# Third layer of a four-layer graph network: the dot's first product moved from VectorE to ScalarE, one tile ahead

### What does this kernel compute?

```python
sj = xs[idx_j]                                  # (e, 128)
vj = xv[idx_j]                                  # (e, 128, 3)
o0a = sj * Y0
o0b = jnp.einsum('efi,ei->ef', vj, Yv) / np.sqrt(3.0)      # the dot
ova = sj[:, :, None] * Yv[:, None, :]                       # the outer product
ovb = vj * Y0
W = (h @ Wf2 + bf2) * rcut_ij[:, None]
m_s = s2 * W[:, :2 * F]                         # s2 = o0a, o0b
m_v = v2 * W[:, 2 * F:4 * F, None]              # v2 = ova, ovb
agg = jax.ops.segment_sum(messages, idx_i, num_segments=n)
```

### Which lines change?

VectorE's first instruction of each message, `v_x * Y_x`, goes. ScalarE makes that product into `l2_first`, a pair of new buffers, for tile t+1 between the outer product and the high part of tile t; that of tile 0 stands ahead of the loop. VectorE waits for it at the head of the message and reads it in the second product.

```diff
+        l2_first = u(2304, 2, F)
...
+                def first_product(t):
+
+                    act.wait_ge(sem("l2_g_ps"), t + 1)
+                    act.activation(l2_first[:, t % 2], l2_bank(t)[:, F:2 * F], ACT.Copy,
+                                   scale=Yv[:, bass.ds(t, 1), 0]).then_inc(sem("l2_first"), 1)
+
...
                         outer(t, j % 2, not (start and j < 2))
+                        if t + 1 < T:
+                            first_product(t + 1)
                         high(t, j % 2, not (start and j < 2))
...
+                first_product(0)
                 group(0, 0, True, False)
...
-                    ts(m[:, 1], x[:, 1], y[:, 0:1], None, ALU.mult).then_inc(sem("l2_dot"), 1)
+                    dve.wait_ge(sem("l2_first"), t + 1)
                     dve.wait_ge(sem(f"in_filter{t % 4}"), 16 * (t // 4 + 1))
                     tt(m[:, 0:9:8], x[:, 0:1].to_broadcast([P, 2, F]), w[:, 0:3:2], ALU.mult).then_inc(sem("l2_sW"), 1)
-                    dve.wait_ge(sem("l2_dot"), t * 3 + 1)
-                    stt(m[:, 1], x[:, 2], y[:, 1:2], m[:, 1], ALU.mult, ALU.add).then_inc(sem("l2_dot"), 1)
+                    stt(m[:, 1], x[:, 2], y[:, 1:2], l2_first[:, q], ALU.mult, ALU.add).then_inc(sem("l2_dot"), 1)
```

More of the change, by code:

```diff
@@ L1567, in message @@
                         dve.wait_ge(sem("l2_lo"), t - 1)
-                    ts(m[:, 1], x[:, 1], y[:, 0:1], None, ALU.mult).then_inc(sem("l2_dot"), 1)
+                    dve.wait_ge(sem("l2_first"), t + 1)
                     dve.wait_ge(sem(f"in_filter{t % 4}"), 16 * (t // 4 + 1))
                     tt(m[:, 0:9:8], x[:, 0:1].to_broadcast([P, 2, F]), w[:, 0:3:2], ALU.mult).then_inc(sem("l2_sW"), 1)
-                    dve.wait_ge(sem("l2_dot"), t * 3 + 1)
-                    stt(m[:, 1], x[:, 2], y[:, 1:2], m[:, 1], ALU.mult, ALU.add).then_inc(sem("l2_dot"), 1)
+                    stt(m[:, 1], x[:, 2], y[:, 1:2], l2_first[:, q], ALU.mult, ALU.add).then_inc(sem("l2_dot"), 1)
                     tt(m[:, 5:8], x[:, 1:4], w[:, 3:4].to_broadcast([P, 3, F]), ALU.mult)
-                    dve.wait_ge(sem("l2_dot"), t * 3 + 2)
+                    dve.wait_ge(sem("l2_dot"), t * 2 + 1)
                     stt(m[:, 1], x[:, 3], y[:, 2:3], m[:, 1], ALU.mult, ALU.add).then_inc(sem("l2_dot"), 1)
-                    dve.wait_ge(sem("l2_dot"), t * 3 + 3)
+                    dve.wait_ge(sem("l2_dot"), t * 2 + 2)
                     tt(m[:, 1], m[:, 1], w[:, 1], ALU.mult).then_inc(sem("l2_msg"), 1)
```

### What does the profiler show before the change?

One profiled execution on the slowest core, in us unless ns is written; L12 is line 12 of the kernel. 1 busy time (PEld: TensorE's weight loads), 2 busy tenths in 40 slices (PEclk: granted clock), 3 DMA queues, 4 the chain that ended last, 5 costly groups with the idle time before them and its releaser, 6 DMA issues.

```text
span 999.5 us, 13605 instructions
## 1 busy us (share of the span) xinstructions
PE 927.5 (93%) x5060; PEld 722.7 (72%) x5060; DVE 663.2 (66%) x1440; ACT 446.8 (45%) x793; POOL 190.6 (19%) x141
## 2 busy tenths in 40 slices
PE   4899998999997899999997699999999999999995
PEld 3666777777775677777765368888888888888852
DVE  8788775567677699999998645545554555444424
ACT  6434232455554677777664233343333333333321
POOL 1000002233444166666660000000000000000000
PEclk9969798899998999999999799999999999999998
DMA  7112122100001333453322200000000000030000
GB/s 275 43 50 91 56 82 92 35 4 2 4 2 45 102 118 125 127 201 122 114 81 64 83 12 22 11 11 11 11 11 11 11 11 11 11 137 1 1 1 21
DMA packets 26600, 55.58 MB, mean 56 GB/s; under 512 B 4302, under 2 KB 4834, under 8 KB 25382
## 3 DMA queue, kind: packets, MB, share of 16 engines
q1 hardware_dynamic: 26534, 54.71, 16.2%
HBM read 37.38 MB, written 17.32 MB: 55 GB/s over the span
## 4 chain that ended last, share of the span: by engine, by line
PE 82%; DVE 14%; ACT 2%; issue 1%; DMA 0%; DVEq 0%; SPq 0%; ACTq 0%
PE PS L780 16%; PE PS L781 15%; PE PS L1107 12%; PE PS L1124 6%; PE PS L1123 6%; PE PS L1122 6%; DVE MSG L1581 2%; PE PS L845 2%; PE PS L923 2%; PE PS L774 2%; PE PS L858 1%; PE PS L1109 1%; PE PS L1110 1%; PE PS L930 1%; PE PS L859 1%; PE PS L860 1%
## 5 line engine op out<-in xcount | busy, mean ns | idle before, releaser
L780 PE MATMUL PS<-MSG,EN 128*128 128x512 f32 x512 | 203.9, 398 | 8.2 <-DVE MSG L1581 7.4
L781 PE MATMUL PS<-MSG,EN 128*128 128x512 f32 x512 | 199.8, 390 | 0.0
L780 PEld LDWEIGHTS PS<-MSG,EN 128*128 128x128 f32 x512 | 96.1, 188 | 42.0 <-DVE MSG L1581 21.3
L735 ACT ACTIVATE MSG<-U 128x512 fp32r<-128x512 f32 x64 | 40.4, 632 | 156.0 <-DVE U L1684 156.0
L781 PEld LDWEIGHTS PS<-MSG,EN 128*128 128x128 f32 x512 | 96.2, 188 | 19.2 <-issue 0.2
L1679 DVE TENSOR_TENSOR HT<-U,HT 128x512 fp32r<-128x512 f32 x64 | 44.3, 692 | 97.8 <-ACT U L738 97.8
L1122 PE MATMUL PS<-W2S,HT 128*128 128x512 f32 x256 | 99.6, 389 | 0.0
L1123 PE MATMUL PS<-W2S,HT 128*128 128x512 f32 x256 | 99.6, 389 | 0.0
L1124 PE MATMUL PS<-W2S,HT 128*128 128x512 f32 x256 | 99.6, 389 | 0.0
L1679 DVE TENSOR_TENSOR MSG<-U,MSG 128x512 fp32r<-128x512 f32 x64 | 44.3, 692 | 82.5 <-ACT U L738 82.5
L471 POOL TENSOR_SCALAR ST<-src_row,node_col 128x512 fp32r<-128x512 uint8 x32 | 49.7, 1566 | 239.7 <-PE PS L930 165.8
(11 more groups left out here) (300 smaller groups left out, 1835.2 us busy)
## 6 DMA issues: line engine op xcount, KB each, us to landing
WN<-l_filter_w SPq DMA_DIRECT2D x64, 256.0 KB, 2.6
l_filter_w<-WN SPq DMA_DIRECT2D x32, 256.0 KB, 2.0
l_filter_w<-HT SPq DMA_DIRECT2D x32, 256.0 KB, 2.0
L<-in_ea64T SPq DMA_DIRECT2D x32, 128.0 KB, 2.7
LW<-in_L_W1ab SPq DMA_DIRECT2D x1, 2048.0 KB, 7.8
WN<-in_L_W SPq DMA_DIRECT2D x2, 1024.0 KB, 5.4
LW<-in_L_W SPq DMA_DIRECT2D x1, 2048.0 KB, 9.9
WN<-in_L_WT SPq DMA_DIRECT2D x1, 1024.0 KB, 7.7
```

Of the source, the lines that this page charges most:

```text
L735: act.activation(hi, x, ACT.Mish).then_inc(sem(f"l3{kind}_hi"), 1)
L780: pe.matmul(o, lhsT, hi, start=start, stop=False, skip_group_check=skip)
L781: return pe.matmul(o, lhsT, lo, start=False, stop=stop, skip_group_check=skip)
```

### How fast was the old version?

| what | value |
|---|---|
| median of the runs | 1002.23 us |
| the profiled execution, its own time and span | 1001.25 us, 999.5 us |
| PE, VectorE, ScalarE, GpSimd busy over the span | 93%, 66%, 45%, 19% |
| PE, VectorE, ScalarE in slices 15 to 21 (350 to 525 us) | 9, 9, and 6 to 7 tenths |
| granted clock over the span; from 390 to 540 us | 0.956; 1.00 |
| chain that ended last, share by engine | PE 82%, VectorE 14%, ScalarE 2% |

### What was expected?

VectorE was taken to bound the third layer's loop, TensorE limiting the gain while filter tiles run. Gains of 4.8 and 4.3 us less 0.4 us lost gave 8.7 us, to 993.5 us, range 990 to 998 us.

### Did it help?

New time over old: 0.9951, so close to no change.

The kernel with the change takes 996.26 us (median of 7 runs, 993.74 to 998.02) against 1000.64 us of the kernel before in the same runs (median of 7, 999.72 to 1002.88). The ratio is 0.9951, 95% interval 0.9934 to 0.9968: faster by 0.5%, 4.4 us by the medians and 4.9 us by the means of the seven runs (1000.99 and 996.09 us). The time lies in the range that was given (990 to 998 us); the gain is about half of the 8.7 us that were summed up.

A forecast was written before the change was run, and what follows sets the result against it.

The forecast's parts named there:

- the 8.7 us that were summed up: Third layer's loop: forecast gain of 4.8 + 4.3 - 0.4 = 8.7 us, to 993.5 us.
- What bounds the loop: Third layer's loop: VectorE never rests at 3.23 us a tile; with filter tiles TensorE limits at 6.36 us a pair.
- the part with filter tiles: 24 pairs of tiles in the loop: each gives back only 0.2 us before TensorE is the limit, 4.8 us.
- the last 16 tiles: Loop's tiles with 12 matmuls, 2.73 us: VectorE stays the limit, gain 16 times 0.27, 4.3 us.
- the loss to the first tile's product: Ahead of the loop: tile 0's first product waits for ScalarE, some 0.4 us lost.
- 8 or 9 tenths: ScalarE's busy share in the loop's stretch, forecast to rise from 6 to 7 tenths.
- That VectorE would never wait for the product: Loop: product made a tile ahead, its gather two ahead, so VectorE should not wait for it.
- The way to the other side: Loop: new product delays the high part, ScalarE sets 3.4 us a tile, about 1009 us; slower had chance 0.06.

### Why was the prediction right in direction and half wrong in size?

**The main cause.** VectorE set the pace of the third layer's loop, and 0.27 us of its 3.23 us per tile, the first product of the dot, went to ScalarE. That made the loop 9.1 us shorter, 213.0 to 203.9 us. With the first product put back on VectorE, into the same new buffer, the loop took 213.2 us and the kernel 1000.8 us, as before the change. Behind the loop the same instructions took 4.2 us longer, 458.5 against 454.3 us, because TensorE's clock stood at its lower level for longer there. The sum of the two is 5.0 us; the medians show 4.4, the means 4.9.

**What bounds the loop: right.** It was said that VectorE does not rest and that TensorE takes over as the limit while filter tiles run (every second tile up to tile 47 brings one, four more matmuls on TensorE). With the change TensorE was busy for 148.00 of 148 us there, and a pair of tiles took 6.35 us, where 28 matmuls of 0.227 us had been counted as 6.36.

**The terms of the loop's sum: right within 0.4 us.** For the part with filter tiles a gain of 4.8 us had been put down, and 23 of its 24 pairs of tiles gave 4.6; for the last 16 tiles 4.3 us, and from the last filter tile to the last sum there were 4.7; the loss to the first tile's product, which now waits for ScalarE, was put at 0.4 us, and it was 0.2 up to the first filter tile. Together 8.7 were forecast for the loop and 9.1 measured.

**ScalarE: right in what counts.** Its new product takes 0.35 us, and ScalarE went to 78% busy where filter tiles run, about as forecast (8 or 9 tenths). That VectorE would never wait for the product was not so: it waited 20 times, 5.8 us in all, nearly all of it where TensorE was the limit. The way to the other side that had been named, ScalarE as pacemaker at 3.4 us a tile, did not come about: ScalarE's rounded high part of the message still waited for TensorE in 62 of 64 tiles. Its price of 1009 us does not follow either: 64 tiles of 3.4 us are 217.6 us, 4.6 us more than the loop before.

**The step that failed: that what the loop gives arrives at the end.** The prediction took the loop's gain straight to 993.5 us, as if the 454 us behind the loop stayed what they were; no term of the sum and no rival named the clock. Those 454 us grew by 4.2 us. In the traces this is three places: the table product of the fourth layer took 16.64 against 15.70 us, that layer's first eight matmuls took 1.6 us more at a clock of 0.69 over the first 5.5 us, and a product near the end 8.83 against 7.13 us. The Trainium skill, on its page "TensorE: Matmul & The Clock Gate", section "Terms", puts the cost of time at half rate at half of that time. The trace agrees: a low stretch of 3.4 us inside the product near the end cost 1.7 us.

**The number: in part luck.** The 993.5 us were counted from 1002.2 us, the median of three runs of the kernel before; seven runs of it gave 1000.6 us. Counted from there the sum gives 991.9 us, 4.3 us below the measured 996.3. That the time lay between 990 and 998 us is owed to the width of the range, for which no reason had been given.

**It is the clock.** This was shown by filling TensorE's gaps behind the loop with useless matmuls, which kept the clock at 1.00: what lies behind the loop then took 451.8 us with and without the change, and the two kernels were 989.5 and 999.3 us, 9.8 us apart instead of 4.4. It is not the traced executions alone: the mean granted clock is 0.954 over the seven runs with the change (0.951 to 0.956) and 0.958 over 51 runs of the kernel before (0.956 to 0.961); where in those runs the difference lies, they do not show.

**Not the new instructions' own doing.** With 4 useless matmuls (0.9 us) ahead of the loop, the trace of the changed kernel showed the short rest behind the loop, 454.2 us, though its median, 996.0 us over four runs, does not; with 4 ahead of the loop, the kernel before showed the long one, 458.4 us, and its median went up to 1007.2 us. Equal gaps of 2.01 us ahead of the fourth layer were followed by a low clock in one trace and by a full one in another. The longer rest hangs on how the work happens to fall against the clock's steps; the change brings it about, as far as these traces go, by ending the loop at another moment. The Trainium skill, on the same page "TensorE: Matmul & The Clock Gate", section "What's actually happening", says that the check behind the clock runs freely and does not start with the kernel. The traces agree: up to the third layer's loop all eleven kernels that were traced hold the same instructions, and TensorE's first matmul starts at 10.1 to 10.3 us in each, but three have a low stretch from about 24 us on, and in the other eight the first one comes only after 45.8 us. That the program has stretches behind the loop in which a few microseconds hang on the clock could be seen in the kernel before, in the granted clock of 0.50 from 559.8 to 570.0 us; whether the fall that the changed kernel gets could have been told from it, no run shows.

**What stays open.** With 9 useless matmuls ahead of the loop most runs of the changed kernel took 4.4 us more, at a mean granted clock of 0.951 to 0.955, while the one trace of it is of an execution that took 995.9 us at 0.960. Where the other runs were at the lower clock is not known. It is not shown either why the changed kernel, started at an arbitrary moment, gets the long rest often enough to show in its median. The traces give a hint: in nine of the eleven the clock's last rise ahead of the loop comes 4.5 to 4.9 us before the loop's first gather, the useless matmuls taken off. So most executions seem to enter the loop at nearly the same step of the clock, and a loop that is 9.1 us shorter would then end at another step in most of them. No run tests this.

### What carries over to other kernels?

Where two engines stand within a few per cent of each other, the gain of relieving one is cut off at the other: count the second engine's instructions per step at their measured pace, and the loop can be forecast to a few tenths of a microsecond, as here (8.7 for 9.1 us). What a stage gives is not yet the program's: look for stretches behind it in which TensorE has gaps and the granted clock falls, and add a few microseconds of either sign to the range for them (here 4.2 us). To judge such a change by measurement, cut the trace at the stage's own instructions, or hold the clock up in both kernels with filler work, and compare those.

### What did the runs show of the hardware that was not expected?

Useless work can pay: 63 matmuls in TensorE's gaps took the changed kernel from 996.3 to 989.5 us, 6.8 us, and the kernel before from 1000.9 to 999.3 us; what the higher clock gave was more than what they took. And 0.9 us of work ahead of a loop cost 5.7 us: the kernel before went from 1001.5 us (the runs on the same chip) to 1007.2 us with 4 matmuls, 4.0 us of it in the 454 us behind the loop. A gap of only 2.0 us, or two of 1.4 and 0.7 us with a short group of transposes between them, was followed by a low stretch of 3.4 us in four of the nine traces without filled gaps (the four with the long rest of 458 us), and by a full clock in the others.
